# The second product of the routed tiles in plain float32, with the buffers of the tile pipeline laid out anew and three sums moved to GpSimd

## The diff under test

`SUB` equals `CH` (512) in this version, so `PARTS` is 1 and a tile has one expert as before; the loops over parts run once, and the number of tiles is the same. What differs:

- The second product takes the gelu's output `g` and W2 as plain float32: 8 matmuls of 128x128 by 128x128 for 16 of 128x128 by 128x256. ScalarE's two copies to `g_hi` and VectorE's two subtractions to `g_lo` are gone, and the bias is added in one VectorE operation for two. The result takes one PSUM bank, not two.
- Turned rows alternate between two banks, and the transposes wait for the tile before the last.
- `w1`, `g`, `xg` lie in graph 7's free state buffers and no longer in `A0`; graph 7's adjacency is loaded and converted at tiles 5 to 14 (before: 21 to 24 and the last two).
- W2 is split for the dense units by two VectorE operations at tiles 17 and 31 (before: in graph 6).
- The sums of graphs 4, 5 and 6 (before: VectorE, at tile 39 and in units 8 and 14) are on GpSimd. Those of 2 and 3 are one tile later (30 and 35).

```diff
-        XT, U, TRF = bank(0), [bank(1), bank(4)], bank(7)
+        XT, U, TRF = [bank(0), bank(3)], [bank(1), bank(4)], bank(7)
-        Y = [psum[:, 5:7, :], psum[:, 2:4, :]]
+        Y = [bank(5).rearrange("p (t d) -> p t d", t=CT), bank(2).rearrange("p (t d) -> p t d", t=CT)]
...
-        SUMS_AT = {0: ('G', 1), 1: ('G', 2), 2: ('F', 29), 3: ('F', 34), 4: ('F', 39), 5: ('D', 8), 6: ('D', 14)}
-        CONVERT_AT = (21, 22, 23, 24)
+        SUMS_AT = {0: ("G", 1), 1: ("G", 2), 2: ("F", FIRST_TILE[1] + 3), 3: ("F", FIRST_TILE[1] + 8),
+                   4: ("P", 0), 5: ("P", 1), 6: ("P", 2)}
+        CONVERT_AT = (5, 6, 7, 8, 9, 10, 11, 14)
+        SPLIT_AT = (17, FIRST_TILE[1] + 4)
...
 gpsimd
+            def total(q):
+                p = q % 2
+                at = 2 * SUMS_AT[q][1]
+                pool.wait_ge(got_in[p], 16 * W * (q // 2 + 1))
+                pool.wait_ge(summed, 2 * q)
+                for h in range(2):
+                    t = slice(CT * h, CT * h + CT)
+                    nc.gpsimd.tensor_tensor(got[:, p, t, 0, :], got[:, p, t, 0, :], got[:, p, t, 1, :], ALU.add).then_inc(pool_sum, 1)
+                for h in range(2):
+                    t = slice(CT * h, CT * h + CT)
+                    pool.wait_ge(pool_sum, at + h + 1)
+                    nc.gpsimd.tensor_tensor(x2_tile(q, CT * h, CT), x2_tile(q, CT * h, CT), got[:, p, t, 0, :], ALU.add).then_inc(summed, 1)
...
-            for q in range(4, LAST):
-                gather(q, 0, T)
+            gather(4, 0, T)
+            total(4)
+            gather(5, 0, T)
+            gather(6, 0, T)
+            total(5)
+            total(6)
...
 scalar, step
-                    for c in range(HC):
-                        act.wait_ge(g_made, 2 * m + c + 1)
-                        nc.scalar.activation(g_hi[p][c], g[p][c], ACT.Copy).then_inc(g_his[c], 1)
...
 vector, step
-                    nc.vector.tensor_tensor(yo[p][:, :, :], y[:, :, 1, :], b2_all[:, bass.ds(expert[m], 1), :].to_broadcast([P, CT, P]),
-                                            ALU.add).then_inc(y_biased, 1)
-                    dve.wait_ge(y_biased, m + 1)
-                    nc.vector.tensor_tensor(yo[p][:, :, :], y[:, :, 0, :], yo[p][:, :, :], ALU.add).then_inc(yo_made, 1)
+                    for h in range(PARTS):
+                        ins = nc.vector.tensor_tensor(yo[p][:, part(h, ST), :], y_bank(s, m)[:, part(h, ST), :],
+                                                      b2_all[:, bass.ds(expert[m][h], 1), :].to_broadcast([P, ST, P]), ALU.add)
+                    ins.then_inc(yo_made, 1)
...
-                    for c in range(HC):
-                        dve.wait_ge(g_his[c], m + 1)
-                        need(dve, down, m - 1)
-                        nc.vector.tensor_tensor(g_lo[p][c], g[p][c], f32(g_hi[p][c]), ALU.subtract).then_inc(g_los, 1)
...
 tensor, step
-                    need(pe, x_lo, m)
+                    need(pe, x_lo, m - 1)
...
-                        ins = nc.tensor.transpose(XT[:, P * t:P * t + P], xg[m % 3][:, t, :], ident[:, :])
+                        ins = nc.tensor.transpose(XT[turned_at(s, m)][:, P * t:P * t + P], xg[m % 3][:, t, :], ident[:, :])
...
-                    pe.wait_ge(g_los, 2 * m + 2)
+                    pe.wait_ge(g_made, 2 * m + 2)
...
-                            for gh in (g_hi, g_lo):
-                                ins = nc.tensor.matmul(y[:, t, :], gh[k][c][:, rows],
-                                                       w2_all[:, bass.ds(e, 1), c, :, :].rearrange("p o s d -> p (o s d)"),
-                                                       start=(c == 0 and gh is g_hi), stop=(c == HC - 1 and gh is g_lo))
+                            ins = nc.tensor.matmul(y_bank(s, m)[:, t, :], g[k][c][:, P * t:P * t + P],
+                                                   w2_all[:, bass.ds(e[t // ST], 1), c, :].rearrange("p o d -> p (o d)"),
+                                                   start=(c == 0), stop=(c == HC - 1))
```

More of the change, by code:

```diff
@@ L27 @@
 WW = 2 * HC * P
+SUB = 512
+PARTS = CH // SUB
+ST = SUB // P
 ROUND_GRAPHS = (5, 2)
@@ L33 @@
 FIRST_GRAPH = [sum(ROUND_GRAPHS[:r]) for r in range(ROUNDS + 1)]
-REG = max(ROUND_GRAPHS) * N + CH
-TILES = [n * N * TOP // CH + E - 1 for n in ROUND_GRAPHS]
+REG = max(ROUND_GRAPHS) * N + SUB
+TILES = [(n * N * TOP // SUB + E - 1 + PARTS - 1) // PARTS for n in ROUND_GRAPHS]
 FIRST_TILE = [sum(TILES[:r]) for r in range(ROUNDS + 1)]
@@ L38 @@
 SPARE = E * REG
-RS = SPARE + CH
+RS = SPARE + SUB
 LAST = B - 1
@@ L149, in gnn_ffn @@
         slots = sb("slots", [P, B * T * TOP], I32)
-        y_rows = sb("y_rows", [P, B * T * TOP], I32)
+        y_rows = slots
         zeros = sb("zeros", [P, 1, P])
@@ L206, in gnn_ffn @@
         counts = sb("counts", [P, B, E])
-        KT = max(ROUND_GRAPHS) * N // CH
-        MOST = max(TILES)
+        KT = max(ROUND_GRAPHS) * N // SUB
+        MOST = max(TILES) * PARTS
         W = T * TOP
         unused = sb("unused", [P, ROUNDS, E])
-        tab_e = sb("tab_e", [P, M], I32)
-        tab_x = sb("tab_x", [P, M], I32)
+        tab_e = sb("tab_e", [P, M * PARTS], I32)
+        tab_x = sb("tab_x", [P, M * PARTS], I32)
         tab_pad = sb("tab_pad", [P, ROUNDS * E], I32)
@@ L226, in gnn_ffn @@
         w1_all = A[1][:, 0:4, :].rearrange("p t n -> p (t n)").rearrange("p (e w) -> p e w", e=E)
[L227 to L230, removed]
+        w1_raw = mem.over("w1_raw", [P, E, HC * P], F32, "stage")[:, :, :]
+        w2_all = mem.over("w2_all", [P, E, HC, P], F32, "A1", 4 * K)
         got = mem.over("got", [P, 2, T, TOP, P], F32, "stage")
         b2_all = mem.over("b2_all", [P, E, P], F32, "xn")
-        w1 = [A[0][:, 4, WW * i:WW * i + WW] for i in range(2)]
-        g = [[rt[c][:, :] for c in range(HC)], [mem.over(f"g1{c}", [P, CH], F32, "A0", 6 * K + c * K // 2)[:, :] for c in range(HC)]]
-        xg = [mem.over(f"xg{i}", [P, CT, P], F32, "A0", 7 * K + i * K // 2) for i in range(2)]
+        w1 = [hN_hi[1][:, :, :].rearrange("p (h t) d -> p h (t d)", h=2), hN_lo[1][:, :, :].rearrange("p (h t) d -> p h (t d)", h=2)]
+        g = [[rt[c][:, :] for c in range(HC)], [mem.over(f"g1{c}", [P, CH], F32, "hT_hi1", c * K // 2)[:, :] for c in range(HC)]]
+        xg = [mem.over(f"xg{i}", [P, CT, P], F32, "hT_lo1", i * K // 2) for i in range(2)]
         xg.append(mem.over("xg2", [P, CT, P], F32, "zt1"))
@@ L238, in gnn_ffn @@
         xT_hi, xT_lo = ag_hi, ag_lo
-        g_hi = [[hT_hi[1][:, c, :] for c in range(HC)], [hN_hi[1][:, CT * c:CT * c + CT, :].rearrange("p t d -> p (t d)") for c in range(HC)]]
-        g_lo = [[hT_lo[1][:, c, :] for c in range(HC)], [hN_lo[1][:, CT * c:CT * c + CT, :].rearrange("p t d -> p (t d)") for c in range(HC)]]
+        row_in = mem.over("row_in", [P, max(ROUND_GRAPHS) * W], F32, "zt0")
+        row_gone = mem.over("row_gone", [P, max(ROUND_GRAPHS) * W], F32, "zt0", max(ROUND_GRAPHS) * W * 4)
+        row_less = mem.over("row_less", [P, max(ROUND_GRAPHS) * W, E - 1], BF16, "beats")
         xd_hi, xd_lo = hT_hi[0], hT_lo[0]
@@ L247, in gnn_ffn, with __init__, part @@
         selT = mem.over("selT", [E, 2, CH], R32, "hN_lo0")
[L248 to L251, removed]
+        w2_hi = mem.over("w2_hi", [P, E, HC, P], R32, "A1", 6 * K)
+        w2_lo = mem.over("w2_lo", [P, E, HC, P], R32, "A0")
+        gm = [[mem.over(f"gm{i}{c}", [P, CH], F32, "A0", 2 * K + (2 * i + c) * K // 2)[:, :] for c in range(HC)] for i in range(2)]
+        yT = [mem.over(f"yT{i}", [P, CH], F32, "A0", 4 * K + i * K // 2) for i in range(2)]
+        gd = [[rt[c][:, :] for c in range(HC)], [mem.over(f"gd1{c}", [P, CH], F32, "A0", 5 * K + c * K // 2)[:, :] for c in range(HC)]]
+        g_hi = [[hT_hi[1][:, c, :] for c in range(HC)], [hN_hi[1][:, CT * c:CT * c + CT, :].rearrange("p t d -> p (t d)") for c in range(HC)]]
+        g_lo = [[hT_lo[1][:, c, :] for c in range(HC)], [hN_lo[1][:, CT * c:CT * c + CT, :].rearrange("p t d -> p (t d)") for c in range(HC)]]
         class Scratch:
-            def __init__(self, below, at):
+            def __init__(self, below, at=0):
                 self.taken = at
-                def part(name, *shape):
-                    v = mem.over(f"{name}_{below}", [P, *shape], F32, below, self.taken)
-                    size = 4
+                def part(name, dt, *shape):
+                    v = mem.over(f"{name}_{below}", [P, *shape], dt, below, self.taken)
+                    size = 2 if dt == BF16 else 4
                     for s in shape:
@@ L263, in part @@
                     return v
[L265 to L272, removed]
+                self.over = part("over", F32, E, KT)
+                self.tiles_of = part("tiles_of", F32, E)
+                self.begins = part("begins", F32, E)
+                self.lower = part("lower", F32, E, E)
+                self.passed = part("passed", BF16, MOST, E)
+                self.skipped = part("skipped", BF16, MOST, E)
```

(116 more changed lines are left out.)

35 lines of the change are left out of this document (14 added, 21 removed).

## The computation

```python
xn = layernorm(x)                      # x: (8, 1024, 128), after the graph network
gate_scores = xn @ Wg + bg             # 8 experts
_, idx = top_k(gate_scores, 2)
mask = one_hot(idx, 8).sum(-2)
h = gelu(einsum('td,edh->teh', xn, W1) + b1)    # H = 256, exact gelu
y = einsum('teh,ehd->ted', h, W2) + b2
x = x + einsum('ted,te->td', y, mask)
```

## Baseline

| | us |
|---|---|
| median of three runs | 753.83 (753.67 to 757.5) |
| the profiled execution's own time | 754.74 |
| its span | 753.0 |
| PE busy | 675.7 (90%) |
| VectorE (DVE) busy | 610.4 (81%) |
| ScalarE (ACT) busy | 401.7 (53%) |
| GpSimd (POOL) busy | 351.6 (47%) |
| GpSimd, one product of 128x512 float32 (L566) | 1.322 |
| GpSimd, one gather (L598), 112 in all | 1.047 |

### Profiler output for the unedited kernel

How to read it: one execution, slowest core, us unless ns; L and a number is a source line. 1 busy time by engine, 2 the same in 40 slices (tenths; PEclk the granted TensorE clock), 3 DMA queues, 4 the chain that set the end, 5 groups by cost and what they waited for, 6 DMA issues and landing times.

```text
span 753.0 us, 11776 instructions
## 1 busy us (share of the span) xinstructions
PE 675.7 (90%) x3529; PEld 555.8 (74%) x3529; DVE 610.4 (81%) x1275; ACT 401.7 (53%) x694; POOL 351.6 (47%) x336
## 2 busy tenths in 40 slices
PE   2899999999999999999988698997889976887986
PEld 2678788788788788788767587986777765876764
DVE  4578887987987988978887598899957797896986
ACT  2246347347247356356346567774633375763865
POOL 2112233166366366366378045007107777751770
PEclk9999999999999999999999799999999999998999
DMA  9314613114115115114324454435731265452122
GB/s 304 118 57 132 216 45 140 57 49 173 60 50 188 44 50 192 43 50 142 95 68 115 148 177 145 127 112 162 224 123 50 77 187 157 136 151 92 48 79 63
DMA packets 55163, 87.36 MB, mean 116 GB/s; under 512 B 8752, under 2 KB 30398, under 8 KB 55102
## 3 DMA queue, kind: packets, MB, share of 16 engines
q1 hardware_dynamic: 44496, 70.28, 28.6%
q0 software_dynamic: 7168, 14.69, 6.8%
q10 hardware_dynamic: 3438, 1.65, 0.8%
HBM read 59.33 MB, written 27.26 MB: 115 GB/s over the span
## 4 chain that ended last, share of the span: by engine, by line
PE 50%; DVE 18%; POOL 13%; issue 9%; DMA 4%; ACT 4%; DVEq 1%; ACTq 1%; SPq 0%; POOLq 0%
PE banks L1276 19%; PE banks L1269 14%; POOL got L598 8%; PE banks L1375 3%; PE banks L1401 3%; PE banks L1233 3%; POOL sorted_x L579 3%; PE banks L1448 2%; PE banks L1438 2%; DVE yo L1091 2%; DVE hN_lo L1111 1%; PE banks L1362 1%; DMA sorted_x<-xr,rows_now 1%; PE banks L1252 1%; DVE hT_lo L1111 1%
## 5 line engine op out<-in xcount | busy, mean ns | idle before, releaser
L579 POOL DMA_INDIRECT sorted_x<-xr,rows_now x112 | 120.6, 1077 | 93.9 <-DVEq L906 61.7
L598 POOL DMA_INDIRECT got<-sorted_y,y_rows x112 | 117.3, 1047 | 86.8 <-DMA sorted_y<-yo 51.3
L1269 PE MATMUL banks<-A,hN_hi 128*128 128x512 f32 x384 | 153.7, 400 | 1.6 <-DVE A L826 1.3
L1269 PE MATMUL banks<-A,hN_lo 128*128 128x512 f32 x384 | 150.5, 392 | 0.0
L566 POOL TENSOR_TENSOR zh<-zt,hT 128x512 f32<-128x512 f32 x42 | 55.5, 1322 | 169.5 <-ACT zt L711 169.5
L697 ACT ACTIVATE ag_hi<-banks 128x512 fp32r<-128x512 f32 x48 | 28.6, 595 | 118.3 <-PE banks L1269 118.3
L1269 PEld LDWEIGHTS banks<-A,hN_hi 128*128 128x128 f32 x384 | 72.4, 189 | 19.3 <-DVE hN_lo L968 3.0
L1269 PEld LDWEIGHTS banks<-A,hN_lo 128*128 128x128 f32 x384 | 72.4, 189 | 14.4
L1375 PE MATMUL banks<-ag_hi,A 128*128 128x512 f32 x168 | 68.0, 446 | 0.4 <-DVE A L1104 0.4
L1015 DVE TENSOR_TENSOR ag_lo<-banks,ag_hi 128x512 fp32r<-128x512 f32 x48 | 32.6, 688 | 41.5 <-ACT ag_hi L697 40.8
L1276 PE MATMUL banks<-hT_hi,wh_hi 128*128 128x512 f32 x144 | 60.1, 417 | 6.8 <-DVE hT_lo L832 2.3
(11 more groups left out here) (199 smaller groups left out, 1724.3 us busy)
## 6 DMA issues: line engine op xcount, KB each, us to landing
stage<-in_adj_dram SPq DMA_DIRECT2D x64, 512.0 KB, 4.4
xg<-sorted_x SPq DMA_DIRECT2D x42, 256.0 KB
sorted_y<-yo SPq DMA_DIRECT2D x42, 256.0 KB
sorted_x<-zeros SPq DMA_DIRECT2D x18, 256.0 KB
out_dram<-x SPq DMA_DIRECT2D x7, 512.0 KB, 3.9
sorted_x<-xr,rows_now POOLq DMA_INDIRECT x112
got<-sorted_y,y_rows POOLq DMA_INDIRECT x112
x<-in_x_dram ACTq DMA_DIRECT2D x2, 512.0 KB, 7.5
```

Of the source, the lines that this page charges most:

```text
L579: nc.gpsimd.indirect_dma_start(out=sorted_x[round_of(b)], out_offset=bass.IndirectOffsetOnAxis(ap=rows_now[:, t, k:k + 1].bitcast(U32), ax ...
L598: nc.gpsimd.indirect_dma_start(out=got[:, q % 2, t, j, :], out_offset=None, in_=sorted_y[r], in_offset=bass.IndirectOffsetOnAxis(ap=y_rows ...
L1269: ins = nc.tensor.matmul(AG[c], h[:, t, :], A[b % 2 if b < LAST else 0][:, t, CH * c:CH * c + CH], start=(t == 0 and h is hidden(l, hN_hi) ...
```

## On the chip

New time over old: 0.9557, so faster.

| | before | after |
|---|---|---|
| median, us | 754.78 (753.67 to 757.5, 4 runs) | 721.81 (716.78 to 722.88, 4 runs) |
| ratio to before | | 0.9557, 95% interval 0.9524 to 0.9591 |
| span of the profiled execution, us | 753.0 | 720.4 |
| PE busy, us | 675.7 (90%) | 664.0 (92%) |
| VectorE busy, us | 610.4 | 537.8 |

The kernel is 33.0 us faster. Two marks divide both spans: the first gather, which needs every store of the first 27 tiles, and ScalarE's first `selT`, which follows the last 15. GpSimd's gathers start at 561.6 us before and 538.6 after; `selT` starts at 688.1 and 653.4.

A forecast was written before the change was run, and what follows sets the result against it. TensorE was taken as almost the bound in the first tiles, GpSimd's gathers behind them, GpSimd's tail last. 753.8 - 17 - 3 - 3 = 731 us, with a little kept back for VectorE's wide splits 732 us, range 721 to 746.

The forecast's parts named there:

- The main cause: First tiles: TensorE idles before the transposes, waiting for VectorE; most of this goes, about 12 us over the 27 tiles.
- First tiles: Stores of the first tiles end about 17 us earlier, from less TensorE idle time and the earlier adjacency load.
- 12 us of idle time: First 27 tiles: most of TensorE's idle time before the transposes goes, about 12 us.
- the adjacency's load: End of the first tiles: loading the last adjacency earlier removes a wait of 4.6 us.
- TensorE's own work stays: Second product: 16 matmuls take 1.91 us; 8 plain float32 ones should again be 16 instructions, like the scores' at 1.69 us.
- From the gathers to the end of the second tiles: Tiles after the sum of graph 3 gain perhaps 3 us more; second tiles end 20 us earlier, near 668.
- GpSimd's gathers carry this part: Behind the first tiles, gathers carry the chain from 561.6 to 654.9 us, not shortened, only starting 17 us earlier.
- The end: After the second tiles: 8 us from the dense units, of which GpSimd's tail gives 5; the sum took 3.
- the dense units would be 8 us shorter: Dense units: VectorE's sums of graphs 5 and 6 leave them, 8 us expected.
- GpSimd would end last: After the second tiles: store, 32 gathers, two sums and last store make 60 us, against 65 before; this tail ends last.
- The rival: Second product: plain float32 products don't overlap weight loads, 3.4 us a tile, 795 us in all; chance of slower 0.05.

The follow-up runs named there:

- The three other variants with these sums: The changed kernel with a single bank for turned rows (720.23 us), with the four operations a tile back (738.68 us), and with both back (737.4 us).

## Looking back

### Why the prediction was right in direction and too small

The prediction was 732 us with a range of 721 to 746; the time is 721.81 us, 0.8 us inside. The terms were further off than that, and in opposite directions: up to `selT` the kernel won 34.7 us where 20 were expected, and behind it it lost 2.1 where 3 were to be won. It is partly luck that the time lies inside the range: with the three sums put back on VectorE it was 718.71 us.

**The main cause, and it held.** The forecast said that TensorE waits for VectorE in the tiles, and that the operations that the plain product makes needless are what the change wins. With the plain product alone in the kernel before (8 matmuls, no high and low copies, one bias addition) the kernel took 720.83 us, against 721.81 with the full change and 753.8 before: that is the whole of the gain. With the form of the matmuls alone, all operations of VectorE and ScalarE kept, it took 753.74 us. With the full change and only ScalarE's two copies and VectorE's two subtractions a tile put back it took 738.68: those four account for 16.9 us of the 33. The other 16 are not split further; the second bias addition is the plain candidate (0.69 us of VectorE a tile), but it was not put back alone.

Another reading would be that the second product had to wait for the chain of gelu, copy and subtraction. The kernel before speaks against it: in 100 us of the first tiles TensorE was idle 0.2 us for it.

```profile
L1401 PE MATMUL banks<-A,hT_hi 128*128 x88 | 21.5, 283 | 0.2 <-DVE hT_lo L1111 0.2
```

VectorE's load a tile, from the mean durations: before 0.68 and 0.69 (result), 0.68 (rest of the turned rows), 0.43 (W1), twice 0.68 (gelu) = 3.85 us, with the conversions, the routing of graphs 5 and 6 and the sums on top, all in one order; after the change 0.69 + 0.69 + 0.44 = 1.8. TensorE's is 3.6 to 3.9. The load before looked smaller than TensorE's only as long as one left out what VectorE does besides the tiles: from 445 to 545 us it was busy 92.5 us, TensorE 87.8.

**First tiles: 17 us expected, 23.0 measured.** The expected sum was 12 us of idle time and 4.6 us of the adjacency's load. The step that failed is that TensorE's own work stays. From the start of the first second product to the end of the last one, before and after:

```profile
431.60:554.00 122.40, 109.41 (x746) 98.31 (x745) 110.51 (x233) 79.84 (x138) 35.78 (x34) 0.99 0.51 163
429.80:534.80 105.00, 103.06 (x746) 95.20 (x745) 66.15 (x157) 51.64 (x85) 35.09 (x34) 0.99 0.60 193
```

TensorE executes the same number of matmul instructions (746). Its idle time fell by 11.1 us, nearly as expected (13.0 to 1.9, all but 0.6 of the 13.0 before transposes), but its busy time fell by 6.3 us too. Of these the second product gives some 3.5 (an estimate: 1.91 less 1.78 us, 27 times). The rest was not taken apart; the pauses have a share, as each costs a little more than the idle time that the profile gives for it. At 494.4 us before the change, for instance, TensorE begins a second product, and the transposes behind it begin 2.52 us later; in an unbroken stream it is 1.90. That is 0.62 us lost, where the profile gives 0.46 us of idle time. Two more terms make up the 23.0 us: the first second product starts 1.8 us earlier, and the last tile's result leaves for DRAM 0.9 us behind its product instead of 4.7, since VectorE no longer waits there for the adjacency (4.6 us were expected) and adds the bias once. The shorter product alone gives nothing while VectorE is late (753.74 us); it counts only once VectorE is out of the way.

**From the gathers to the end of the second tiles: 3 us expected, 11.7 measured.** The step that failed is that GpSimd's gathers carry this part up to the landing of graph 3's rows. It held for the 52 gathers up to the scale of graph 7: from the first gather to `r_rstd` it took 70.5 us before and 68.8 after. Behind it, to `selT`, it took 56.1 us before and 46.0 after. The waits of the kernel before, 560 to 700 us (us in total, times, longest), say how firmly the later gathers held the chain:

```profile
DVE got L994 <- DMA got<-sorted_y,y_rows: 3.8, 2, 2.7
```

VectorE had come to that sum only 2.7 us or less before the gathers landed. A chain of waits names the last to arrive, not by how much. Behind `r_rstd` TensorE waited 9.0 us before transposes and 2.8 us before a second product, both times for VectorE; after the change 5.2 us, for VectorE's copy of W1, once. With the plain product alone, the sums where they were, the whole part took 114.4 us, as after the change (114.8), so what the plain product takes off VectorE suffices.

**The end: 3 to 5 us gain expected, 2.1 us loss measured.** It was expected that the dense units would be 8 us shorter without VectorE's sums, and that GpSimd would end last, after 60 us; the text gave 5 us for that and the sum took 3 (with 5 it comes to 729 us). GpSimd's sizes were about right: the gathers of graphs 5 and 6 took 42.6 us for 41 expected, the two sums 5.0 and 6.2 us for 5.3 each, and its last addition ended at 710.9, 57.5 us behind `selT`. What the forecast put at nothing is what GpSimd's sums do to VectorE beside them: they held it up, so that the dense units ended last after all. The timeline after (start us, us, engine):

```profile
699.23 7.61 DVE L1191 TENSOR_TENSOR hN_lo<-gm,hN_hi 128x512 fp32r<-128x512 f32 x2
...
699.66 2.52 POOL L629 TENSOR_TENSOR got<-got 128x512 f32<-128x512 f32 x2
...
702.12 2.48 POOL L633 TENSOR_TENSOR x<-x,got 128x512 f32<-128x512 f32 x2
...
704.75 3.23 POOL L629 TENSOR_TENSOR got<-got 128x512 f32<-128x512 f32 x2
705.21 0.29 PEld L1472 LDWEIGHTS banks<-hN_hi,w_hi 128*128 128x128 f32 x1 [4.85 <-DVE hN_lo L1191]
705.21 0.79 PE L1472 MATMUL banks<-hN_hi,w_hi 128*128 128x512 f32 x1 [4.43 <-DVE hN_lo L1191]
705.38 0.33 PEld L1472 LDWEIGHTS banks<-hN_lo,w_hi 128*128 128x128 f32 x1
705.81 0.63 PE L1472 MATMUL banks<-hN_lo,w_hi 128*128 128x512 f32 x1
```

One VectorE subtraction with both inputs in SBUF, 0.69 us otherwise, ran from 699.2 to 705.2, 5.9 us, past the end of the four operations of the first of GpSimd's two sums (704.6). TensorE idled 4.4 us for it, and then ran the next matmuls at about half pace, 0.42 us from one to the next for 0.23. The busy time by stretch (PE, PEld, DVE, ACT, POOL, then the granted clock):

```profile
653.40:699.60 46.20, 44.10 (x237) 33.52 (x234) 37.89 (x57) 37.41 (x59) 33.23 (x33) 1.00 0.24 64
699.60:711.40 11.80, 7.33 (x22) 4.85 (x21) 11.70 (x7) 3.55 (x6) 11.15 (x9) 0.73 0.17 50
705.20:708.60 3.40, 3.35 (x9) 1.92 (x10) 3.30 (x4) 1.12 (x2) 3.40 (x3) 0.50 0.52 154
```

The granted clock was 0.50 behind that idle time, the lower level (1.2 GHz). What the stall cost can be estimated from the chain: this subtraction and the two steps of products behind it took 12.4 us (699.2 to 711.7), the same steps in the unit before 4.0 (690.7 to 694.7), so about 8.4 us. By the same estimate the units would have ended some 58.6 us behind `selT` without it, and GpSimd's tail, whose last store follows its last addition at 57.5 us and takes about 3 us to land, would have been the last, as forecast. With the sums of graphs 4, 5 and 6 on VectorE no subtraction took over 0.76 us, and the last part took 63.5 us instead of 67.0. The Trainium skill's page "SBUF — State Buffer", section "Who interferes with whom", says that a VectorE instruction with two SBUF inputs contends with a GpSimd instruction that reads SBUF, and that the later one waits for the whole of the other. The trace agrees in kind, but the wait spans four GpSimd instructions in a row, not one, and by its recorded start the VectorE instruction was the earlier by 0.4 us.

**The rest of the change sums to about nothing.** The second bank for the turned rows gives nothing (720.23 us without it). With the plain product alone the chain still held 8.6 us of waiting for the last adjacency's load, and the gathers started 2.8 us later than with the full change; GpSimd's sums cost 3.3 us at the end. The adjacency load was not tried by itself.

**The rival fell.** The forecast's way to a slower kernel was that plain float32 matmuls would not overlap with their weight loads and take 3.4 us a tile, a price that no row shows; the rows show 1.78.

### What to carry to other kernels

When an engine does several small jobs in one order, count all it does in the stretch and not only its share of the loop: VectorE's 3.85 us a tile looked harmless beside TensorE's 3.93, but at 92.5 busy us in 100 it set the pace, and a faster matmul or another bank only lengthened or moved TensorE's wait. A chain of waits shows who came last but not by how much; look at the length of the one wait where it enters a long run of another engine's work before you call that run the bound. Before sums go to an otherwise idle GpSimd, look for VectorE operations with two SBUF inputs on the critical path beside them.

### What the runs showed of the hardware that was not expected

- A VectorE subtraction of two SBUF tiles (128x512 float32, 0.69 us) took 5.93 us beside four back-to-back GpSimd additions of 1.2 to 1.3 us each. The three other variants with these sums show it too (5.81, 5.92 and 5.24 us). Beside gathers that GpSimd issues, at 0.95 us each, the same subtraction kept its 0.69 us.
- Eight plain float32 matmuls of 128x128 by 128x128 (16 instructions) took 1.78 us, no more than sixteen float32r ones of 128x128 by 128x256 at 1.91 us, and their weight loads overlapped with them.
- A pause of TensorE cost more than its recorded idle time: with 0.46 us of idle time the transposes began 0.62 us later than in an unbroken stream. In the chain this shows as 0.63 us for the four transposes after a pause and 0.44 without one, though from their start to that of the next matmul it took 0.38 and 0.36 us.
